# A graph network on one core: edge counts gathered in order of use beside the first attention sum, and read in long runs by the two block sums

## The chip, the cores and the metric

The kernel runs on 1 core of one Trainium2 chip. The metric is the device time of one launch in microseconds (us), the median of several runs.

## The reference

Four graph layers stand one after the other, each followed by a residual sum and a layer norm: `x = layernorm(x + layer(x))`. There are 3125 nodes of 128 features and 103,125 edges, sorted by destination. Cut to what the change is about:

```python
# layer 0: softmax over the edges of a node, weights from a relation's logit
coefs = ex / row_sum[rows];  out0 = relu(segment_sum(coefs[:, None] * x[cols], rows))
# layer 1: two GCN convolutions over the same edges
def gcn_conv(x, edge_index, W, b, n):
    h = x @ W
    norm = dinv[row] * dinv[col]
    return segment_sum(norm[:, None] * h[row], col) + b
h = relu(gcn_conv(x, edge_index, W1, b1, n))
h = relu(gcn_conv(h, edge_index, W2, b2, n))
# layer 2: a matrix per relation type and a weight per edge; layer 3: two layers of typed attention
```

All arithmetic of the segment sums is float32.

## The kernel before

The nodes are laid out as 25 tiles (`NT`) of 125 nodes, padded to 128 partitions. The program is a row of phases. Each phase is a `Phase` with its own buffers and semaphores, and all engines meet at a barrier at its end, so phases never overlap. Nothing schedules the work: each engine runs its own written list of instructions, and semaphores join them.

**Counts.** Layer 1 does not gather edges. It multiplies by a matrix of edge counts: for each pair of a destination tile `t` and a source tile `a` there is a 128x128 float32 square that holds how many edges run from each node of `a` to each node of `t`. There are 25 x 25 = 625 such pairs. The squares are built beside the scatter `scat_d` by `max_blocks_program` (L852). It works through 1432 windows of at most 128 edges, adds up a running square over the windows of one pair, and ACT writes every running square, 8 at a time, to the DRAM array `blocks` (L996). Only the square of a pair's last window is complete. `phase_windows` writes the number of that last window for each pair to the DRAM array `block_last` (L1107), in the order `t * 25 + a`.

**First attention sum** (`phase_sum`, called as `sum0`, L1656). The edges stand in 832 chunks of 128. A group is 8 chunks (`GC`), and `IT` = 52 loop steps hold two groups each, one per buffer `k`. For a group, POOL issues 8 indirect DMAs that gather 128 rows of 512 B each into `ring` (L1696); it waits until PE has used the same buffer two groups earlier (`s_full`). SP loads a broadcast row of destinations (L1707) once DVE has used the last one (`s_turned`). DVE makes the one-hot matrices (L1715, L1722), scales the gathered rows once they have landed (L1757) and adds the results of PE to the accumulator (L1734). ACT computes one exp per group (L1785), PE the matmuls (L1796, L1822). SP has nothing else to do in this phase. `sum3` is the same function without the rows and the exp.

**Block sums** (`phase_block_sum`, L2092, called as `sum1` and `sum2`). For each destination tile `t`, PE adds up 25 matmuls of 128x128x128, one for each source tile `a`, in one PSUM bank, and DVE copies it out. The 25 squares of a tile are loaded from `blocks` into one half of `block_in`, which has two halves; tile `t` waits until tile `t - 2` is summed (`s_sum`). SP loads the squares 0 to 12 and ACT 13 to 24. Each square is a DMA of its own of 64 KB, 128 partitions x 512 B, whose source address comes from a register. The registers of a tile are filled by one TENSOR_LOAD from the SBUF array `last`:

```python
for t in range(NT):
    if t >= 2:
        eng.wait_ge(s_sum, t - 1)
    _, at = nc.values_load_multi_w_load_instructions(last[0:1, t * NT + a0:t * NT + a1], ...)
    for a, v in zip(range(a0, a1), at):
        eng.dma_start(block_in[:, t % 2, a, :], blocks[bass.ds(v, 1), :, :].rearrange(...)).then_inc(s_in[t % 2], 16)
```

PE waits for all 25 squares of a tile at once (`s_in`). Between the two block sums stand a DVE pass, a transpose and the dense part of the layer (`gcn`).

Of the kernel before, what the change touches and what calls it, by code (L numbers as in the profile page):

```python
# [12 lines left out]
P = 128  # L13
# [1642 lines left out]
def phase_sum(nc, S, name, H, records, tile_of, table, field, row_of=None, weight=False):  # L1656
# [6 lines left out]
    with Phase(nc, name) as ph:  # L1663
# [5 lines left out]
        if H:  # L1669
            row = ph.sb("row", [P, 2, GC * P], BF16)  # L1670
            hot_t = ph.sb("hot_t", [P, 2, GC * P], BF16)
            mx_parts = ph.sb("mx_parts", [P, NT, 3, H], BF16)
            rest = ph.sb("rest", [P, NT, H])
            dist = ph.sb("dist", [P, 2, GC, H])
            ps_e = ph.ps("e", [P, 2, 512])
            s_row, s_turned = ([ph.sem(f"{n}{k}") for k in range(2)] for n in ("row", "turned"))
            s_me, s_dist, s_exp, s_split = (ph.sem(n) for n in ("me", "dist", "exp", "split"))
        fields = records[:].bitcast(F32)
# [5 lines left out]
        with nc.Block() as block:  # L1684
# [14 lines left out]
            if H:  # L1699
                @block.sync  # L1700
                def _(sp):
                    @each(sp, IT)
                    def _(i):
                        for k in range(2):
                            if later(i):
                                sp.wait_ge(s_turned[k], i)
                            sp.dma_start(row[:, k, :], row_of[bass.ds((i * 2 + k) * (GC * P), GC * P)].partition_broadcast(P)).then_inc(s_row[k], 16)  # L1707

# [383 lines left out]
def phase_block_sum(nc, S, name, source, table, blocks, last_of):  # L2092

    HALF = 13
    with Phase(nc, name) as ph:
        last = ph.sb("last", [1, NT * NT], I32)
        block_in = ph.sb("block", [P, 2, NT, P])
        ps = ph.ps("ps", [P, 2, 512])
        s_last, s_table, s_sum, s_ev = (ph.sem(n) for n in ("last", "table", "sum", "ev"))
        s_in = [ph.sem(f"in{k}") for k in range(2)]  # L2100
        with nc.Block() as block:

            def fetch(eng, eng_type, a0, a1):
                eng.wait_ge(s_last, 16)
                for t in range(NT):
                    if t >= 2:
                        eng.wait_ge(s_sum, t - 1)
                    _, at = nc.values_load_multi_w_load_instructions(
                        last[0:1, t * NT + a0:t * NT + a1], engines=[eng_type], min_val=0, max_val=NW - 1,
                        skip_runtime_bounds_check_because="the last window of a bucket")  # L2110
                    for a, v in zip(range(a0, a1), at):
                        eng.dma_start(block_in[:, t % 2, a, :], blocks[bass.ds(v, 1), :, :].rearrange("w s d -> s (w d)")).then_inc(s_in[t % 2], 16)

            @block.sync
            def _(sp):
                sp.dma_start(last[:], last_of.unsqueeze(0)).then_inc(s_last, 16)
                fetch(sp, mybir.EngineType.SP, 0, HALF)

            @block.scalar
            def _(act):  # L2120
                fetch(act, mybir.EngineType.Activation, HALF, NT)
# [9 lines left out]
            def _(pe):  # L2131
                pe.wait_ge(s_table, 1)
                for t in range(NT):
                    pe.wait_ge(s_in[t % 2], (t // 2 + 1) * NT * 16)
# [169 lines left out]
def gnn_program(nc, A, out):  # L2304
# [7 lines left out]
    def dram(name, shape, dt=F32):  # L2312
        return nc.dram_tensor(name, shape, dt, kind="Internal").ap()
# [3 lines left out]
    blocks, block_last = dram("blocks", (BI * 4 * WG, P, P)), dram("block_last", (NB,), I32)  # L2317
    chunk_rows = dram("chunk_rows", (NCH, 2 * P))
# [4 lines left out]
    with main:  # L2323
# [12 lines left out]
        with ExitStack() as first:  # L2336
# [34 lines left out]
            phase_sum(nc, S, "sum0", 1, rec_s, tile_s, A["x"], 0, row_s)  # L2371
# [19 lines left out]
        with ExitStack() as gcn:  # L2391
# [3 lines left out]
            phase_block_sum(nc, S, "sum1", S.x, t, blocks, block_last)  # L2395
# [12 lines left out]
            phase_block_sum(nc, S, "sum2", S.h, t, blocks, block_last)  # L2408
# [124 lines left out]
```

## Time and profile before

| | us |
|---|---|
| median of 3 runs | 9964.13 |
| lowest and highest of them | 9955.42, 9973.85 |
| the profiled execution, its own time | 9972.31 |
| span of its trace | 9970.4 |
| POOL busy in the span | 5197.2 (52%) |
| DVE busy | 5997.3 (60%) |
| PE busy | 5593.8 (56%) |
| ACT busy | 2112.3 (21%) |

No engine is busy for more than 60% of the span, and the 16 DMA engines move 98 GB/s on average. The span is a chain of phases with different limits, so each phase has to be read by itself: which engine or queue in it is never waiting, and which wait of the others ends last. The profile names a DMA's issue by the queue of its engine (SPq, ACTq), and the time of a DMA is seen in what waits for it. All stretches below are given in us from the start of the span.

### The profile page before, as it was taken

What the parts mean: (1) busy time and instruction counts of PE and PEld (TensorE: products, weight loads), DVE (VectorE), ACT (ScalarE), POOL (GpSimd) and SP (SyncE); (2) the same over time, 40 slices, a digit from 0 to 9 for tenths busy, and PEclk for the clock granted to TensorE, in tenths of its full rate; (3) what the DMA queues carried; (4) which work ended last, traced back from release to release, by engine and by line L of the source; (5) the groups of instructions that cost most, each with busy time, mean ns of one, the idle gap of its engine ahead of it and who ended that gap; (6) DMA issues with size and microseconds to landing.
All of it is one profiled execution on the core that took longest, in us unless ns stands there. A gap on an engine that the chain in (4) does not pass through costs nothing. (4 is left out here: it accounts for less than half of the span.)

```text
span 9970.4 us, 154434 instructions
## 1 busy us (share of the span) xinstructions
PE 5593.8 (56%) x40227; PEld 4708.8 (47%) x40228; DVE 5997.3 (60%) x16389; ACT 2112.3 (21%) x4125; POOL 5197.2 (52%) x5010
## 2 busy tenths in 40 slices
PE   2664882444444444566333358667774686677754
PEld 1443772222234444565333347355663684466644
DVE  6669995888864544202444432577775525777756
ACT  0120003666630000000000000433332004333320
POOL 0688776777527777000777720077774000677750
PEclk6555555555555556788656579666666896566667
DMA  4001441333312223344211121944443109444430
GB/s 147 21 23 44 142 141 47 85 86 85 93 55 76 76 76 72 112 116 143 64 51 51 52 37 36 395 120 124 123 123 71 24 1 393 140 123 124 123 82 19
DMA packets 775788, 976.42 MB, mean 98 GB/s; under 512 B 230819, under 2 KB 589788, under 8 KB 749508
## 3 DMA queue, kind: packets, MB, share of 16 engines
q0 software_dynamic: 186880, 336.04, 13.5%
q1 hardware_dynamic: 290422, 415.17, 12.3%
q10 hardware_dynamic: 298318, 223.32, 7.7%
q8 instruction: 64, 1.05, 0.0%
q14 instruction: 104, 0.85, 0.0%
HBM read 639.97 MB, written 329.94 MB: 97 GB/s over the span
## 5 line engine op out<-in xcount | busy, mean ns | idle before, releaser
L1376 POOL DMA_INDIRECT att_ring<-kv_rows,rec_d x1664 | 1718.1, 1033 | 1968.4 <-issue 1153.3
L1822 PE MATMUL sum_o<-sum_ring,sum_hot 128*128 128x129 f32 (+1 forms) x3328 | 777.2, 427 | 1260.1 <-DVE sum_ring L1765 695.5
L1822 PEld LDWEIGHTS sum_o<-sum_ring,sum_hot 128*128 128x128 f32 x3328 | 723.3, 330 | 1294.5 <-issue 1294.4
L824 POOL DMA_INDIRECT rec_s_dram<-scat_s_stage,scat_s_slots x806 | 1032.2, 1281 | 550.7 <-DMA scat_s_slots<-slot_s 309.3
L1696 POOL DMA_INDIRECT sum_ring<-rows,rec_d x832 | 798.8, 960 | 991.0 <-ACTq L1684 724.7
L1696 POOL DMA_INDIRECT sum_ring<-in_x,rec_s x832 | 810.2, 974 | 506.8 <-issue 264.6
L1518 PE MATMUL att_o<-att_ring,att_hot 128*128 128x144 f32 x3328 | 811.5, 432 | 373.1 <-DVE acc L1419 373.1
L1518 PEld LDWEIGHTS att_o<-att_ring,att_hot 128*128 128x128 f32 x3328 | 753.7, 315 | 408.5 <-issue 227.4
L824 POOL DMA_INDIRECT rec_d_dram<-scat_d_stage,scat_d_slots x806 | 774.6, 961 | 260.4 <-issue 235.7
L1506 PE MATMUL att_q<-att_q_parts,att_hot_t 128*128 x4992 | 672.0, 263 | 231.5 <-issue 156.7
L1419 DVE TENSOR_TENSOR acc<-acc,att_o 128x144 f32 x1664 | 505.4, 304 | 342.3 <-issue 114.3
L1506 PEld LDWEIGHTS att_q<-att_q_parts,att_hot_t 128*128 128x128 bf16 x4992 | 502.7, 101 | 416.0 <-issue 284.9
L1734 DVE TENSOR_TENSOR acc<-acc,sum_o 128x129 f32 (+1 forms) x1664 | 478.9, 288 | 214.5 <-DVE acc L1734 12.3
L2048 PE MATMUL kqv_ps<-kqv_only,kqv_w 128*128 128x128 f32 x3200 | 505.1, 278 | 91.0 <-DVE kqv_only L2032 49.0
L1043 PE MATMUL scat_d_w<-h 128*128 128x128 bf16 x1440 | 187.1, 311 | 554.3 <-DVE h L902 554.1
L2048 PEld LDWEIGHTS kqv_ps<-kqv_only,kqv_w 128*128 128x128 f32 x3200 | 429.3, 193 | 100.3 <-issue 100.3
L987 ACT ACTIVATE scat_d_gap<-scat_d_col_s,raw 128x128 bf16<-128x128 f32 x1448 | 442.0, 387 | 20.7 <-ACT h L992 10.1
L2138 PE MATMUL sum_ps<-t,sum_block 128*128 128x128 f32 x2500 | 351.2, 310 | 165.7 <-DMA sum_block<-blocks 165.7
L2032 DVE SCALAR_TENSOR_TENSOR kqv_only<-kqv_types,xt 128x128 f32 (+1 forms) x800 | 170.4, 286 | 450.6 <-PE kqv_ps L2048 409.5
L1765 DVE TENSOR_TENSOR sum_ring<-sum_ring,rec_d 128x1024 f32<-128x1024 f32 x104 | 127.5, 1226 | 498.0 <-DMA sum_ring<-rows,rec_d 498.0
L2138 PEld LDWEIGHTS sum_ps<-t,sum_block 128*128 128x128 f32 x2500 | 342.1, 225 | 175.0 <-DMA sum_block<-blocks 143.0
L1043 PEld LDWEIGHTS scat_d_w<-h 128*128 128x128 bf16 x1440 | 144.6, 143 | 583.5 <-DVE acc L925 568.3
(499 smaller groups left out, 11891.8 us busy)
## 6 DMA issues: line engine op xcount, KB each, us to landing
kv_rows<-expkv_out SPq DMA_DIRECT2D x200, 1024.0 KB, 11.2
blocks<-acc ACTq DMA_DIRECT2D x135, 512.0 KB, 3.2
att_row<-row_d SPq DMA_DIRECT2D x208, 256.0 KB
acc<-dst_key ACTq DMA_DIRECT2D x62, 832.0 KB, 6.3
sum_block<-blocks SPq DMA_DIRECT2D x650, 64.0 KB
sum_block<-blocks ACTq DMA_DIRECT2D x600, 64.0 KB
sum_row<-row_s SPq DMA_DIRECT2D x104, 256.0 KB
att_ring<-kv_rows,rec_d POOLq DMA_INDIRECT x1664
```

The source lines that it names most:

```text
L824: pool.indirect_dma_start(records, bass.IndirectOffsetOnAxis(ap=slots[:, k, c:c + 1].bitcast(U32), axis=0), stage[:, k, c, :], None).then_ ...
L987: ab = nc.scalar.activation(gap[:, j, :], col_s[:], ACT.Abs, bias=S.win_s[:, bass.ds(w * WG + j, 1)])
L1043: mm = nc.tensor.matmul(ps_w[:, h, j * P:(j + 1) * P], hot_s[:, u, h * 4 + j, :], hot_d[:, u, h * 4 + j, :], start=True, stop=True)
L1376: pool.indirect_dma_start(ring[:, g % U, c, 0:2 * D], None, table, bass.IndirectOffsetOnAxis(ap=records[:, at, field:field + 1].bitcast(U3 ...
L1419: nc.vector.tensor_tensor(a, a, sums(c).unsqueeze(1), ALU.add).then_inc(s_add, 1)
L1506: mm = nc.tensor.matmul(ps_q[:, k, c * P:(c + 1) * P], hot_t[:, k, c * P:(c + 1) * P], q_parts[:, bass.ds(tiles[c], 1), t, :].rearrange("p ...
L1518: mm = nc.tensor.matmul(sums(c), hot[:, r % 2, c, :], ring[:, r, c, V:V + AW], start=True, stop=True)
L1696: pool.indirect_dma_start(ring[:, k, c, 0:D], None, table, bass.IndirectOffsetOnAxis(ap=records[:, at, field:field + 1].bitcast(U32), axis ...
L1734: nc.vector.tensor_tensor(a, a, sums(k, c).unsqueeze(1), ALU.add).then_inc(s_add[k], 1)
L1822: mm = nc.tensor.matmul(sums(k, c), hot[:, k, c, :], ring[:, k, c, :], start=True, stop=True)
L2048: mm = nc.tensor.matmul(ps[o][:, 0:P], left, right, start=(t == 0), stop=(t == R16 - 1))
L2138: mm = nc.tensor.matmul(ps[:, t % 2, 0:D], block_in[:, t % 2, a, :], table[:, a, :], start=(a == 0), stop=(a == NT - 1))
```

## The change

A new DRAM array `packed` of 128 x 625 x 128 float32 (41 MB) is laid out as [partition, pair, column]. In `sum0`, SP loads `block_last` first. Then, behind each group's row load, it fills 6 registers by one TENSOR_LOAD and issues 6 DMAs from DRAM to DRAM, each of which copies the final square of one pair from `blocks` to its place in `packed`: 64 KB, whose source is contiguous and whose destination is 128 pieces of 512 B, 320,000 B apart. After 104 groups, one copy is left (104 x 6 + 1 = 625). At its end SP waits until all copies have landed. In both block sums the loads of the 13 and 12 squares of a tile become one DMA on each queue, at fixed addresses, with 6656 B and 6144 B in a row for each partition. The array `last` and its loads go from these phases. The bytes that the block sums read are the same.

```diff
--- before.py
+++ after.py
@@ -1653,7 +1653,7 @@
                 ch.link(nc.vector.tensor_tensor(hag[:], hag[:], got[:, :, 0:D], ALU.add))
 
 
-def phase_sum(nc, S, name, H, records, tile_of, table, field, row_of=None, weight=False):
+def phase_sum(nc, S, name, H, records, tile_of, table, field, row_of=None, weight=False, gather_blocks=()):
 
 
 
@@ -1675,6 +1675,10 @@
             ps_e = ph.ps("e", [P, 2, 512])
             s_row, s_turned = ([ph.sem(f"{n}{k}") for k in range(2)] for n in ("row", "turned"))
             s_me, s_dist, s_exp, s_split = (ph.sem(n) for n in ("me", "dist", "exp", "split"))
+        if gather_blocks:
+            blocks, packed, last_of = gather_blocks
+            last = ph.sb("last", [1, NB], I32)
+            s_last, s_packed = ph.sem("last"), ph.sem("packed")
         fields = records[:].bitcast(F32)
 
         def sums(k, c):
@@ -1699,12 +1703,27 @@
             if H:
                 @block.sync
                 def _(sp):
+                    def pack(b, n):
+                        _, at = nc.values_load_multi_w_load_instructions(
+                            last[0:1, bass.ds(b, n)], engines=[mybir.EngineType.SP], min_val=0, max_val=NW - 1,
+                            skip_runtime_bounds_check_because="the last window of a bucket")
+                        for j, v in enumerate(at):
+                            sp.dma_start(packed[:, bass.ds(b + j, 1), :].rearrange("s b d -> s (b d)"),
+                                         blocks[bass.ds(v, 1), :, :].rearrange("w s d -> s (w d)")).then_inc(s_packed, 16)
+
+                    HALF_STEP = NB // IT // 2
+                    sp.dma_start(last[:], last_of.unsqueeze(0)).then_inc(s_last, 16)
+                    sp.wait_ge(s_last, 16)
+
                     @each(sp, IT)
                     def _(i):
                         for k in range(2):
                             if later(i):
                                 sp.wait_ge(s_turned[k], i)
                             sp.dma_start(row[:, k, :], row_of[bass.ds((i * 2 + k) * (GC * P), GC * P)].partition_broadcast(P)).then_inc(s_row[k], 16)
+                            pack((i * 2 + k) * HALF_STEP, HALF_STEP)
+                    pack(IT * 2 * HALF_STEP, NB - IT * 2 * HALF_STEP)
+                    sp.wait_ge(s_packed, NB * 16)
 
             @block.vector
             def _(dve):
@@ -2089,36 +2108,29 @@
                 ch.link(nc.vector.tensor_tensor(m, m, wide(scale[:], K), ALU.mult))
 
 
-def phase_block_sum(nc, S, name, source, table, blocks, last_of):
+def phase_block_sum(nc, S, name, source, table, packed):
 
     HALF = 13
     with Phase(nc, name) as ph:
-        last = ph.sb("last", [1, NT * NT], I32)
         block_in = ph.sb("block", [P, 2, NT, P])
         ps = ph.ps("ps", [P, 2, 512])
-        s_last, s_table, s_sum, s_ev = (ph.sem(n) for n in ("last", "table", "sum", "ev"))
+        s_table, s_sum, s_ev = (ph.sem(n) for n in ("table", "sum", "ev"))
         s_in = [ph.sem(f"in{k}") for k in range(2)]
         with nc.Block() as block:
 
-            def fetch(eng, eng_type, a0, a1):
-                eng.wait_ge(s_last, 16)
+            def fetch(eng, a0, a1):
                 for t in range(NT):
                     if t >= 2:
                         eng.wait_ge(s_sum, t - 1)
-                    _, at = nc.values_load_multi_w_load_instructions(
-                        last[0:1, t * NT + a0:t * NT + a1], engines=[eng_type], min_val=0, max_val=NW - 1,
-                        skip_runtime_bounds_check_because="the last window of a bucket")
-                    for a, v in zip(range(a0, a1), at):
-                        eng.dma_start(block_in[:, t % 2, a, :], blocks[bass.ds(v, 1), :, :].rearrange("w s d -> s (w d)")).then_inc(s_in[t % 2], 16)
+                    eng.dma_start(block_in[:, t % 2, a0:a1, :], packed[:, t * NT + a0:t * NT + a1, :]).then_inc(s_in[t % 2], 16)
 
             @block.sync
             def _(sp):
-                sp.dma_start(last[:], last_of.unsqueeze(0)).then_inc(s_last, 16)
-                fetch(sp, mybir.EngineType.SP, 0, HALF)
+                fetch(sp, 0, HALF)
 
             @block.scalar
             def _(act):
-                fetch(act, mybir.EngineType.Activation, HALF, NT)
+                fetch(act, HALF, NT)
 
             @block.vector
             def _(dve):
@@ -2131,7 +2143,7 @@
             def _(pe):
                 pe.wait_ge(s_table, 1)
                 for t in range(NT):
-                    pe.wait_ge(s_in[t % 2], (t // 2 + 1) * NT * 16)
+                    pe.wait_ge(s_in[t % 2], (t // 2 + 1) * 2 * 16)
                     if t >= 2:
                         pe.wait_ge(s_ev, t - 1)
                     for a in range(NT):
@@ -2315,6 +2327,7 @@
     rec_d_dram, rec_s_dram = dram("rec_d_dram", (NSLOT, RD), I32), dram("rec_s_dram", (NSLOT, RS), I32)
     row_d, row_s = dram("row_d", (NSLOT,), BF16), dram("row_s", (NSLOT,), BF16)
     blocks, block_last = dram("blocks", (BI * 4 * WG, P, P)), dram("block_last", (NB,), I32)
+    packed = dram("packed", (P, NB, P))
     chunk_rows = dram("chunk_rows", (NCH, 2 * P))
     rows8 = dram("rows8", (N_PAD * R8, D))
     kv_rows = dram("kv_rows", (N_PAD * R32, 2 * D))
@@ -2368,7 +2381,7 @@
                 phase_scatter(nc, S, "scat_d", slot_d, pack_d, RD, rec_d_dram, rec_d, [max_blocks_program(nc, S, rec_s, tile_s, blocks)])
 
             phase_rows(nc, S, "rows_s", ((rec_s[:].bitcast(F32)[:, :, 1], row_s, BF16),))
-            phase_sum(nc, S, "sum0", 1, rec_s, tile_s, A["x"], 0, row_s)
+            phase_sum(nc, S, "sum0", 1, rec_s, tile_s, A["x"], 0, row_s, gather_blocks=(blocks, packed, block_last))
 
         def after_attention(dve, ch, y, ph):
             total = ph.sb("total", [P, NT])
@@ -2392,7 +2405,7 @@
             t = sb(gcn, "t", [P, NT, D])
             xt = sb(gcn, "xt1", [P, N_PAD])
             bias = sb(gcn, "b2", [P, D])
-            phase_block_sum(nc, S, "sum1", S.x, t, blocks, block_last)
+            phase_block_sum(nc, S, "sum1", S.x, t, packed)
             with Phase(nc, "self1") as ph:
                 s_dve = ph.sem("dve")
                 with nc.Block() as block:
@@ -2405,7 +2418,7 @@
 
             phase_transpose(nc, S, "tr1", t, xt)
             phase_gcn_dense(nc, S, xt, A["W1"], A["b1"], A["W2"], S.h)
-            phase_block_sum(nc, S, "sum2", S.h, t, blocks, block_last)
+            phase_block_sum(nc, S, "sum2", S.h, t, packed)
 
             def after_gcn(dve, ch, y, ph):
                 ch.link(nc.vector.tensor_tensor(t[:], t[:], S.acc[:, :, 0:D], ALU.add))
```

The order of instructions on SP's queue shows both places. A name in brackets is the semaphore's as first allocated; it is used again under that name by later phases. First, the start of the first block sum on SP. Before, these rows open the phase, the last two are followed by 12 more such pairs, and then the next TENSOR_LOAD:

```order
L2116 DMA sum_last<-block_last 1x625
L2108 TENSOR_LOAD sum_last [waits const_iota]
L2112 ISA
L2112 DMA sum_block<-blocks 128x128
L2112 ISA
```

Now the whole phase on SP is this, from the branch that enters it to the one that enters the next phase:

```order
L2127 UNCONDITIONAL_BRANCH [waits barrier_Pool_Activation_PE_DVE_SP_release]
L2125 DMA sum_block<-packed 128x1664 x2
L2125 DMA sum_block<-packed 128x1664 [waits const_ident] x23
L2119 UNCONDITIONAL_BRANCH
L2167 UNCONDITIONAL_BRANCH [waits barrier_Pool_Activation_PE_DVE_SP_release]
L2169 DMA gcn_w<-in_W 128x256
L2170 DMA gcn_w<-in_W 128x2x128
```

The 25 TENSOR_LOADs and 325 addressed loads of one block sum on SP have become 25 loads with fixed addresses, with the wait for tile `t - 2` from the third on. ACT's queue changes in the same way, with 12 squares in place of 13.

Second, SP in the first attention sum. Before, this is all of it:

```order
L1707 DMA sum_row<-row_s 128x1024 x2
L95 UNCONDITIONAL_BRANCH
L1707 ISA [waits scat_s_bk_masked]
L1707 DMA sum_row<-row_s 128x1024
L1707 ISA [waits scat_s_bk_ahead]
L1707 DMA sum_row<-row_s 128x1024
L95 REGISTER_ALU
L95 COMPARE_AND_BRANCH
```

Now a group of the loop stands as follows; the last two rows are followed by 5 more such pairs, and then by the next group's wait:

```order
L95 UNCONDITIONAL_BRANCH
L1723 ISA [waits scat_s_bk_masked]
L1723 DMA sum_row<-row_s 128x1024
L1707 ISA
L1707 TENSOR_LOAD sum_last
L1711 ISA
L1711 DMA packed<-blocks 128x128
```

The row load keeps its place right behind the wait for DVE, and a TENSOR_LOAD and six copies now stand between it and the wait of the next group.

## Rows read from the trace of the kernel before

**Rows 1.** Busy time by stretch: first attention sum, first block sum, typed matmuls, table writing.
```profile
core 0: us, PE busy (x) PEld busy (x) DVE busy (x) ACT busy (x) POOL busy (x), PEclk, DMA share, GB/s
2906.00:3998.00 1092.00, 516.14 (x4160) 486.99 (x4160) 537.04 (x1254) 22.99 (x105) 810.24 (x832) 0.59 0.29 75
4072.00:4326.00 254.00, 174.84 (x1250) 170.30 (x1250) 10.79 (x26) 0.00 (x0) 0.00 (x0) 0.83 0.57 163
5950.00:6100.00 150.00, 139.29 (x1219) 137.07 (x1220) 43.66 (x205) 7.39 (x37) 0.00 (x0) 1.00 0.00 0
...
6300.00:6400.00 100.00, 68.28 (x632) 42.75 (x624) 52.29 (x83) 42.03 (x79) 0.00 (x0) 0.67 1.01 419
```

**Rows 2.** Who waited in the first block sum, 4072 to 4326 us.
```profile
PE sum_ps L2138 <- DMA sum_block<-blocks: 82.6, 24, 17.5
```

**Rows 3.** SP's queue in the first block sum: timeline, TENSOR_LOADs (ns min/median/max), its waits.
```profile
4072.27 0.23 SPq L2116 DMA_DIRECT2D sum_last<-block_last  x1
4074.92 7.02 SPq L2112 DMA_DIRECT2D sum_block<-blocks  x13
...
4084.83 6.53 SPq L2112 DMA_DIRECT2D sum_block<-blocks  x13
...
L2108 SPq TENSOR_LOAD <-sum_last x50: 965/2667/2687, 4073.5 to 4631.0; - x50
...
SPq L2108 <- PE sum_ps L2138: 11.4, 12, 1.9
```

**Rows 4.** Timeline of PE's tiles in the first block sum, its first to last end.
```profile
4085.12 7.29 PE L2138 MATMUL sum_ps<-t,sum_block 128*128 128x128 f32 x50 [17.47 <-DMA sum_block<-blocks]
...
4124.00 8.30 PE L2138 MATMUL sum_ps<-t,sum_block 128*128 128x128 f32 x50 [5.06 <-DMA sum_block<-blocks]
...
4222.53 5.85 PE L2138 MATMUL sum_ps<-t,sum_block 128*128 128x128 f32 x50 [1.89 <-DMA sum_block<-blocks]
...
4325.13 0.29 DVE L2128 COPY acc<-sum_ps 128x128 f32<-128x128 f32 x1 [5.29 <-PE sum_ps L2138]
```

**Rows 5.** Loads and writes of long runs: page's issues, SP's waits and the `rec_d` stretch, 2666 to 2674.3.
```profile
blocks<-acc ACTq DMA_DIRECT2D x135, 512.0 KB, 3.2
...
acc<-dst_key ACTq DMA_DIRECT2D x62, 832.0 KB, 6.3
...
SPq L814 <- DMA rec_d<-rec_d_dram: 8.1, 1, 8.1
...
q1 hardware_dynamic: 144, 2.13, 73.6%
```

**Rows 6.** Timeline: the second block sum's first issue and last copy.
```profile
4392.71 0.30 SPq L2116 DMA_DIRECT2D sum_last<-block_last  x1
...
4650.99 0.29 DVE L2128 COPY acc<-sum_ps 128x128 f32<-128x128 f32 x1 [12.31 <-PE sum_ps L2138]
```

**Rows 7.** POOL's gathers of the first attention sum: ns min/median/max, the wait for PE.
```profile
L1696 POOL DMA_INDIRECT sum_ring<-in_x,rec_s x832: 940/944/1998, 2906.0 to 3980.9; - x167
...
  PE sum_o L1822: 0.9, 3
```

**Rows 8.** Page: groups of POOL's instructions; and the DMA queues of 1700 to 2600 us.
```profile
L824 POOL DMA_INDIRECT rec_d_dram<-scat_d_stage,scat_d_slots x806 | 774.6, 961 | 260.4 <-issue 235.7
...
L1376 POOL DMA_INDIRECT att_ring<-kv_rows,rec_d x1664 | 1718.1, 1033 | 1968.4 <-issue 1153.3
...
q10 hardware_dynamic: 144415, 72.82, 29.6%
```

**Rows 9.** Timeline of one group of the first attention sum.
```profile
3309.32 0.94 POOL L1696 DMA_INDIRECT sum_ring<-in_x,rec_s  x1 [0.30 <-issue]
...
3311.82 1.26 DVE L1757 TENSOR_TENSOR sum_ring<-sum_ring 128x1024 f32<-128x1024 f32 x1 [3.71 <-DMA sum_ring<-in_x,rec_s]
...
3313.32 3.71 PE L1822 MATMUL sum_o<-sum_ring,sum_hot 128*128 128x129 f32 x16 [4.98 <-DVE sum_ring L1757]
...
3320.56 0.94 POOL L1696 DMA_INDIRECT sum_ring<-in_x,rec_s  x1 [0.30 <-issue]
```

## The prediction

> **What bounds the kernel now.** I read the busy time by stage first, to see which engine each stage that the change touches is short of. The change touches two kinds of stage: the first attention sum, 2906 to 3998 us, and the two block sums, 4072 to 4326 us [rows 1] and from 4392 us on [rows 6]. In the first, POOL is busy 810 of 1092 us and the 16 DMA engines 0.29; in the first block sum PE is busy 175 of 254 us, nobody is full, and the DMA engines stand at 0.57.
>
> Then the list of waits of a block sum, for who is late: PE waits for `sum_block` 24 times, 82.6 us in the first one alone [rows 2]. Is it the bytes or the issue? The DMA share of 0.57 says it isn't the bytes. In the timeline of SP's queue, 13 block loads come in a run of 6.53 to 7.02 us, the runs start 9.9 us apart, and between two runs stands a TENSOR_LOAD of 2.667 us median [rows 3]. A run is 12 steps and one issue of some 0.3 us: (6.53 - 0.3)/12 = 0.52 us a step. So 13 x 0.52 + 2.67 = 9.4 us per tile is what SP needs merely to hand out its half, and it waited for PE just 11.4 us in that whole sum [rows 3]. The tiles take (4325.1 - 4085.1)/25 = 9.6 us each [rows 4]. **The block sums are bound by the issue of 625 small loads, each with an address out of a register.** ACT does the same for the other 12 columns.
>
> PE's own 25 matmuls of a tile take 5.85 us after a wait of 1.89 us and 8.30 us after one of 5.06 [rows 4]; the granted clock is 0.83 on average over the stage [rows 1], so it goes to the lower of its two levels at times. A long stretch of the same float32 matmuls at 93% busy had 1.00 for 150 us [rows 1], so a PE that is kept fed should stay at 5.85.
>
> **The change, part by part.**
>
> *Block sums.* Per tile 13 loads, 13 address registers and one TENSOR_LOAD on SP, and 12 and one on ACT, become one load on each queue, of 128 runs of 6656 and 6144 B. Issue falls from 9.4 us to some 0.3. What is late next is the fetch itself: with two buffers, the load of tile t is issued when tile t-2 is summed. Let F be that time until the data has landed and the signal seen. Then a tile takes P = the larger of 5.85 + 0.15 and (F + 0.15 + 5.85)/2. F has no row of its own. From below: a 512 KB write lands 3.2 us after its issue [rows 5]; at the 419 GB/s that writes of long runs reach [rows 1] its data are 1.25 us, so 1.95 are fixed; with 1.64 MB at the same 419 GB/s = 3.9 and 0.1 for the signal F = 5.9, P = 6.0. From above: 832 KB, in 128 runs of 6656 B, took 6.3 us from issue to landing [rows 5], which is half a tile; the other half, at the pace of `rec_d` (2.13 MB, waited for 8.1 us [rows 5], 263 GB/s), adds 3.0: F = 9.3, P = 7.65. I take F = 6.6, nearer the low end, by the row that is nearest in size: 1.64/2.13 of 8.1 us is 6.2, and issue and signal add 0.4. **P = 6.3 us.**
> One whole sum is then F 6.6 + a first tile at the low clock 7.4 (7.29 before [rows 4]) + 24 x 6.3 = 165.2 us. Before, from the first issue to the last PE end, it is 4325.1 - 4072.3 = 252.8 and 4651.0 - 4392.7 = 258.3 [rows 3, 4, 6]; the load of `last` and the wait for it go in this too. Gain 87.6 + 93.1 = **181 us** (low end: 5.9 + 7.4 + 144 = 157.3, gain 196; high end: 9.3 + 8 + 183.6 = 200.9, gain 109). If packets cost as before, the engines would need 0.57 x 9.7 = 5.5 us a tile, still under PE's 5.85.
> The Trainium skill, "DMA: Bandwidth & Descriptors", section "Anatomy of one DMA", fits a DMA as 2.0 us + bytes/436e3; an estimate by it is 5.8 us for 1.64 MB, P = 6.0 and a gain of 196 us, at the low end of the range by rows. No row here has that shape.
>
> *First attention sum: SP.* Its queue held 104 row loads and slept between. It now issues, per group of 8 gathers, one row, one TENSOR_LOAD of 6 values and 6 copies: 0.4 + at most 2.67 + 6 x 0.52 = 6.2 us by the block sum's rows [rows 3]. POOL takes 8 x (0.944 + 0.30) = 10.0 us for a group [rows 7, 9], so SP keeps up. The row of a group goes out ahead of its copies and is wanted two groups later, so no row comes late but the first two: the load of `last` with its wait and TENSOR_LOAD was 2.65 us before (4072.27 to 4074.92 [rows 3]), and 6 copies stand ahead of the second row as well. That shifts the first exp by 1 to 2 us, and the 3.5 us that each group has to spare (below) take it in. Cost 0. The last copies go out before 3955, the stage ends at 3998: the added wait is over by then.
>
> *First attention sum: POOL's gathers.* The stage runs at POOL's pace: it waited for PE 0.9 us in all [rows 7]. Copies can hurt it in two ways. (a) Each gather instruction gets longer. Nearest row: the scatter of `rec_d_dram`, beside block writes in 512 B packets that hold the DMA engines for 29.6% of the time, took 961 ns mean [rows 8]; the stage itself has 810.24/832 = 974 [rows 1]. Farthest: attention, whose gathers fetch rows twice as long, 1033 ns [rows 8]. So 0 to 832 x 59 ns = 49 us; a gain has no reason here. I take 5 us, nearest the 512 B row. (b) Gathers land later. Now the scaling on DVE begins 1.56 us after a group's last gather (3310.26 to 3311.82), PE is through at 3317.03, and POOL comes back to that buffer at 3320.56: 3.5 us to spare [rows 9]. The copies are 6 x 8 packets per DMA engine and group. A 512 B packet cost 0.296 x 900 us x 16/144415 = 29.5 ns writing to DRAM [rows 8]; with DRAM at both ends I take up to 60. That is 1.4 to 2.9 us in a group of 10.0 us, beside 2.9 of today: share 0.43 to 0.58, and a gather, of one packet per engine, waits a packet or two. Cost 0, covered by the 3.5 us.
>
> **Sum.** Profiled execution 9972.3 us (span 9970.4) - 181 + 5 = 9796. Its own time stands 8.2 us above the median of the three runs, 9964.1, so the median comes to **9788 us**.
>
> **Rivals.**
> 1. *The fetch becomes the bound.* F at its high end or PE at the lower clock, because each tile still waits. For: two buffers only, and 8.3 us for a tile after a long wait [rows 4]. Against: waits of up to 1.9 us left 5.85. F at 9.3 gives 9964 - 109 + 5 = 9860; every tile at 8.3 gives 2 x (6.6 + 25 x 8.3) = 428 against 511, gain 83, 9886.
> 2. *The gathers pay.* POOL at attention's 1033 ns: +49, 9832. For: single gathers of the stage already take up to 2.0 us against a median of 0.944 [rows 7], so something holds them up now and then. Against: 961 ns beside block writes.
> 3. *A gather's signal is held back by the copies' writes to DRAM.* A 512 KB write lands in 3.2 us [rows 5]. With one outstanding the lag is 1.6 + 3.2 = 4.8, just inside 1.6 + 3.5 = 5.1; with two it is 8.0, 2.9 us late for each pair of groups: 52 x 2.9 = 151 us, 9939. The Trainium skill, same page, section "Why a DMA increments its semaphore by 16 and not by 1", has such a rule: the increment lands only after every earlier write of that DMA engine, across its queues. The trace before, where writes to DRAM never stand beside these gathers, can't show it.
> 4. *Slower than before: the copies saturate the DMA engines.* A packet from DRAM to DRAM, in 128 pieces 320,000 B apart, costs N ns; a group is then 2.9 + 0.048 N us. Above N = 148 the group leaves 10.0 us, at N = 184 the whole gain is gone; at 200 it is 12.5 us, 104 x 2.5 = 260, 9964 - 181 + 260 = 10043. Against: 29.5 ns where one side is DRAM, and 60 if the sides add up.
> 5. *It does not free the issue:* PE stays at 9.6 us a tile for a reason that I have not seen. Then 9969.
>
> **Chances.** Forecast 0.70; rival 1 0.11; 2 0.08; 3 0.04; 4 0.04; 5 0.03. A measurement of this kernel can tell about 0.2%, 20 us, from no change. Faster: forecast, 1, 2 and 3 = 0.93; same: 0.03; slower: 0.04. Range: from 9764 (low F and no cost at POOL give 9964 - 196 = 9768) to 9870, which takes in F at its high end (9860) and POOL at attention's pace (9832); beyond it lie the low clock, rivals 3 to 5 and some doubt on F, near 0.2.
>
> **What would show it.** Right: `sum_block` loads, 50 each on SP and ACT; tiles 6.0 to 6.8 us apart at 5.85 us of PE, granted clock over 0.95 in both block sums, DMA near 260 GB/s; the first attention sum still 1092 +- 10 us with its gathers at 974 to 985 ns mean, and DVE still starting to scale 1.5 to 2 us after a group's last gather [rows 9]. Wrong: a lag of over 5 us from last gather to scaling, POOL waiting for PE, gathers over 1000 ns, DMA share over 0.9 there, or PE waits over 2 us a tile.

## The result, and the profile after

The changed kernel takes 9786.5 us (median, 9784.2 to 9789.5), the kernel before 9964.0 in the same comparison: ratio 0.9822, 95% interval [0.9805, 0.9839]. A second comparison on another occasion (e12 below) gave 9785.3 us, 0.9816 [0.9803, 0.9830]. The prediction was 9788 us.

The profiled spans are 9970.4 and 9782.3 us, 188.1 apart. Read along the barriers between the phases, the difference stands in three places. The first block sum begins 11.6 us earlier (4060.69 for 4072.27 us), so that much came from what lies ahead of it. It takes 167.1 us for 252.8, and the second 167.4 for 258.3; between the two sums and behind them nothing changed by more than a microsecond. The busy time by stretch of the changed kernel, for the first attention sum and both block sums (of the kernel before, the first two are in [rows 1], the ends of the third in [rows 6]):

```profile
core 0: us, PE busy (x) PEld busy (x) DVE busy (x) ACT busy (x) POOL busy (x), PEclk, DMA share, GB/s
2907.00:3988.00 1081.00, 516.46 (x4160) 487.07 (x4160) 533.99 (x1254) 23.00 (x105) 797.58 (x832) 0.58 0.42 114
4060.00:4228.00 168.00, 146.08 (x1250) 143.18 (x1250) 10.67 (x26) 0.00 (x0) 0.00 (x0) 0.96 0.68 245
4294.00:4463.00 169.00, 146.58 (x1250) 143.68 (x1250) 11.02 (x27) 0.00 (x0) 0.00 (x0) 0.97 0.68 243
```

PE's granted clock went from 0.83 to 0.96 in the block sums: it no longer waits up to 5.5 us between two tiles, but 2.3 at most. A tile takes 5.75 to 5.85 us in the timeline now, the first one apart; before, many took 7.3 to 8.8. DMA moves 243 to 245 GB/s there for 163 before, at a share of 0.68 for 0.57. In the first attention sum the share rose from 0.29 to 0.42 with the copies.

The tiles of the first block sum, in the timeline: SP's first issue, a pair of tiles, the next pair, the last tile and DVE's last copies of both sums.

```profile
4060.69 40.12 SPq L2125 DMA_DIRECT2D sum_block<-packed  x7
4067.40 13.76 PE L2150 MATMUL sum_ps<-t,sum_block 128*128 128x128 f32 x100 [11.34 <-DMA sum_block<-packed]
4082.32 11.43 PE L2150 MATMUL sum_ps<-t,sum_block 128*128 128x128 f32 x100 [1.16 <-DMA sum_block<-packed]
...
4227.81 0.29 DVE L2140 COPY acc<-sum_ps 128x128 f32<-128x128 f32 x1 [6.72 <-PE sum_ps L2150]
...
4462.31 0.29 DVE L2140 COPY acc<-sum_ps 128x128 f32<-128x128 f32 x1 [6.66 <-PE sum_ps L2150]
```

From the first matmul to the last it is (4227.8 - 4067.4)/25 = 6.4 us a tile, 9.6 before [rows 4]. The tiles come in pairs: two run back to back in 11.43 us, and then PE waits 1.16 us. Why 1.16 shows in SP's queue. The load of tile 2 goes out the moment tile 0 is summed:

```profile
4075.60 12.92 SPq L2125 DMA_DIRECT2D sum_block<-packed  x3
```

Its matmuls start at 4082.32, so the fetch takes 6.7 us, over a microsecond longer than the 5.6 us of the tile that covers it. This is all that PE waited for data in the first sum, 11.3 us of it before the first tile:

```profile
PE sum_ps L2150 <- DMA sum_block<-packed: 25.6, 15, 11.3
```

In the first attention sum the copies left next to no mark on the engines. These are POOL's gathers (the page's line):

```profile
L1700 POOL DMA_INDIRECT sum_ring<-in_x,rec_s x832 | 797.6, 959 | 507.8 <-issue 265.1
```

What DVE and POOL waited for in the stage; the first row is of the kernel before:

```profile
DVE sum_ring L1757 <- DMA sum_ring<-in_x,rec_s: 441.4, 104, 7.5
...
DVE sum_ring L1776 <- DMA sum_ring<-in_x,rec_s: 429.0, 104, 7.4
POOL sum_ring L1700 <- PE sum_o L1841: 1.5, 5, 0.3
```

And SP's own waits:

```profile
SPq L1723 <- DVE sum_hot_t L1741: 331.4, 96, 5.3
SPq L1688 <- PEq L1688: 41.6, 1, 41.6
SPq L1688 <- DMA packed<-blocks: 1.8, 1, 1.8
```

A gather takes 959 ns for 974 before [rows 1]; POOL waited for PE 1.5 us in all, for 0.9 [rows 7]; DVE's wait for gathered rows is 429.0 us, for 441.4. SP still waits for DVE 96 times, 331.4 us: some 3.4 us of each group are left over. The final wait of SP for the last copies cost 1.8 us, while it would have waited 41.6 us for the barrier anyway. The timeline of one group shows that the scaling on DVE starts 1.7 us after a group's last gather (issued at 3312.50, over at 3313.4), 1.56 before [rows 9], and what SP issues meanwhile. Over all 104 groups the median of this lag is 1.70 us for 1.58 before. It is 1.60 to 1.62 in the three runs below without copies in this stage, and 1.70 or 1.71 in every run with single copies, so the copies do hold the gathered rows up, by 0.1 us. The rows:

```profile
3312.50 0.94 POOL L1700 DMA_INDIRECT sum_ring<-in_x,rec_s  x1 [0.30 <-issue]
...
3315.17 1.23 DVE L1776 TENSOR_TENSOR sum_ring<-sum_ring 128x1024 f32<-128x1024 f32 x1 [3.97 <-DMA sum_ring<-in_x,rec_s]
...
3318.19 0.34 SPq L1723 DMA_DIRECT2D sum_row<-row_s  x1
...
3320.23 4.50 SPq L1711 DMA_DIRECT2D packed<-blocks  x6
```

SP's instructions of the copies (ns min/median/max), over the whole stage:

```profile
L1707 SPq TENSOR_LOAD <-sum_last x105: 293/961/1305, 2907.9 to 3942.7; - x105
...
L1711 SPq FUSED_REGOPS  x625: 37/64/79, 2908.9 to 3943.1; - x157
L1711 SPq DMA_DIRECT2D packed<-blocks x625: 432/522/646, 2909.1 to 3943.2; - x157
```

The DMA queue of SP (packets, MB, share of 16 engines) and the number of copies, 2950 to 3900 us:

```profile
q1 hardware_dynamic: 94373, 61.34, 21.5%
packed<-blocks SPq DMA_DIRECT2D x564, 64.0 KB
```

Six copies take 4.5 to 4.7 us, 0.78 each: the issue itself is 522 ns here, and the registers of two dynamic addresses come on top. The 564 copies of this window are 72,192 packets of 512 B. Without the rows' 7.9% (the share of the queue before, in 2906 to 3998 us), 13.6% of 950 us x 16 / 72,192 = 28.6 ns a packet. The queue also holds some 16 packets more for each copy, whose time is counted in.

### The profile page after: what moved, and what is told of

Read it like the earlier page. It is cut to its first block and busy times, and to the rows that moved or that the text cites. A ratio compares the mean times of both kernels' runs of the same rounds, so it can differ in the third digit from the quotient of the medians.

```text
span 9782.3 us, 153379 instructions
## 1 busy us (share of the span) xinstructions
PE 5540.4 (57%) x40227; PEld 4658.9 (48%) x40228; DVE 5991.8 (61%) x16389; ACT 2111.6 (22%) x4125; POOL 5183.9 (53%) x5010
## 3 DMA queue, kind: packets, MB, share of 16 engines
q0 software_dynamic: 186880, 336.04, 13.6%
## 5 line engine op out<-in xcount | busy, mean ns | idle before, releaser
L1958 DVE COPY expkv_out<-expkv_ps 128x512 f32<-128x512 f32 x400 | 257.1, 686 | 236.0 <-DMA kv_rows<-expkv_out 206.8
L1776 DVE TENSOR_TENSOR sum_ring<-sum_ring 128x1024 f32<-128x1024 f32 x104 | 127.7, 1228 | 429.0 <-DMA sum_ring<-in_x,rec_s 429.0
```

Source lines behind the costliest of these rows:

```text
L1958: copy(out[:, r, :, :, j * K:(j + 1) * K].rearrange("p t z o -> p z t o"), ps[:, w % 2, j, :].rearrange("p (z t o) -> p z t o", z=2, o=K)) ...
```

## The experiments

A tile's time is that of the first block sum, first to last matmul, over 25; it is 9.60 us before and 6.41 after. The medians of e1 to e4, of e5 to e8 and of e9 to e12 come from three comparisons apart, so the ratios are the surer column. e10, and e3 below, add up other squares than the final ones. e1 and e8 differ from their neighbours in one thing more than the table says: they read `packed`, where the pieces of a square stand 320,000 B apart, while before, e2, e7, e9 and e10 read squares of 64 KB in one piece. No run takes the two apart.

| | buffers | loads a tile | address | runs | us a tile | median us | ratio to before |
|---|---|---|---|---|---|---|---|
| before | 2 | 25 | register, TENSOR_LOAD a tile | 512 B | 9.60 | 9964.0 | 1 |
| e1 | 2 | 25 | fixed | 512 B | 8.06 | 9875.3 | 0.9905 [0.9889, 0.9922] |
| e2 | 2 | 2 | fixed | 512 B | 7.39 | 9841.9 | 0.9875 [0.9858, 0.9891] |
| changed | 2 | 2 | fixed | 6.6 KB | 6.41 | 9786.5 | 0.9822 [0.9805, 0.9839] |
| e7 | 3 | 25 | register, TENSOR_LOAD a tile | 512 B | 9.34 | 9944.3 | 0.9974 [0.9964, 0.9984] |
| e10 | 3 | 25 | register, one TENSOR_LOAD | 512 B | 7.18 | 9841.8 | 0.9875 [0.9860, 0.9890] |
| e8 | 3 | 25 | fixed | 512 B | 6.56 | 9795.2 | 0.9823 [0.9807, 0.9839] |
| e9 | 3 | 2 | fixed | 512 B | 5.70 | 9754.6 | 0.9785 [0.9770, 0.9800] |
| e4 | 3 | 2 | fixed | 6.6 KB | 5.68 | 9748.1 | 0.9779 [0.9763, 0.9796] |

### e1: one by one again, at fixed addresses

```diff
-                    eng.dma_start(block_in[:, t % 2, a0:a1, :], packed[:, t * NT + a0:t * NT + a1, :]).then_inc(s_in[t % 2], 16)
+                    for a in range(a0, a1):
+                        eng.dma_start(block_in[:, t % 2, a, :], packed[:, t * NT + a, :]).then_inc(s_in[t % 2], 16)
```

PE counts 25 loads a tile again in place of 2.

> The changed kernel, but its block sums load the 625 squares from the packed array one by one again, 13 on SP and 12 on ACT a tile, at fixed addresses: no TENSOR_LOAD, no address register. Theory A (the time was the issue of loads that each take a register, and the TENSOR_LOAD ahead of them): a step falls from 0.52 to some 0.38 us, 13 steps are 4.9 us, F = 7.0 us, a tile 6.5 to 6.9 us: 9790 to 9810 us. Theory B (the long runs of 6.6 KB made the gain, small packets are slow to move): the tile stays near 9.6 us, 9930 to 9970 us.

Measured 9875.3 us, 8.06 us a tile: between the theories. SP's loads, ns min/median/max:

```profile
L2126 SPq DMA_DIRECT2D sum_block<-packed x650: 323/432/1672, 4063.0 to 4544.0; - x163
```

The stretch of the first block sum, columns as above:

```profile
4072.00:4273.00 201.00, 158.71 (x1248) 155.67 (x1249) 6.99 (x24) 0.00 (x0) 0.00 (x0) 0.92 0.69 195
```

Back to back, a fixed DMA's issue takes 432 ns at the median, not the 333 of a load with a register, so the step fell only from 0.52 to 0.47 us. 13 x 0.47 = 6.1 us of issue, plus the 2.3 to 3.1 us from SP's last issue to PE's start where PE waits (by the timeline), make F about 9 us. PE's granted clock is 0.92, and the tile after a wait mostly takes 7.5 us. Registers and TENSOR_LOADs are 1.5 of the 3.2 us that the change saves a tile, and the rest needed the long loads, or something that they stand for.

### e2 and e3: short runs, and no copies

```diff
-    packed = dram("packed", (P, NB, P))
+    packed = dram("packed", (NB, P, P))
-                    eng.dma_start(block_in[:, t % 2, a0:a1, :], packed[:, t * NT + a0:t * NT + a1, :]).then_inc(s_in[t % 2], 16)
+                    eng.dma_start(block_in[:, t % 2, a0:a1, :], packed[t * NT + a0:t * NT + a1, :, :].rearrange("b s d -> s b d")).then_inc(s_in[t % 2], 16)
```

The destination of each copy follows the new layout.

> The changed kernel, but the packed array is laid out square by square, so the one load per queue and tile is of 512 B pieces, and the copy of a square is contiguous on both sides. Theory A: the DMA engines need 200 x 27.8 ns = 5.6 us a tile for such packets, F = 7.6 us, a tile 6.8 us: 9800 to 9815 us. Theory B: near 9.6 us a tile, 9930 to 9970 us.

Measured 9841.9 us, 7.39 us a tile. One DMA a queue, but 512 B at a time, gives back 55 us of the changed kernel's gain. The first fetch, from issue to PE's first matmul, takes 9.2 us in place of 6.7. Theory A had the size of the term too small, theory B fell.

e3 takes `gather_blocks` out of the call of the first attention sum and hands `blocks` to the block sums in place of `packed`.

> As e2, but nothing is copied: the first attention sum is that of before, and the block sums load the squares 0 to 624 of the array of running squares by their place, so they add up wrong counts. Theory A (the copies cost the first attention sum nothing): within 10 us of e2, and that stage takes 1075 to 1092 us in both. Theory C (they cost something that lies hidden in the gain, through POOL's gathers): 20 to 50 us less than e2.

Measured 9844.0 us beside e2's 9841.9 on the same chip. So 41 MB of copies, read and written, cost this kernel nothing that can be measured. The gathers agree. The page's line of e2:

```profile
L1700 POOL DMA_INDIRECT sum_ring<-in_x,rec_s x832 | 800.8, 962 | 509.2 <-issue 265.1
```

And of e3:

```profile
L1700 POOL DMA_INDIRECT sum_ring<-in_x,rec_s x832 | 801.8, 964 | 508.2 <-issue 264.2
```

### e4: three buffers

```diff
-                    if t >= 2:
-                        eng.wait_ge(s_sum, t - 1)
+                    if t >= 3:
+                        eng.wait_ge(s_sum, t - 2)
```

and `t % 3` for `block_in` and `s_in`, with PE's count to match.

> The changed kernel with three halves of block_in in place of two, so that the load of tile t waits for tile t-3. Theory A (the next bound is the fetch of 6.6 us behind a buffer that comes free late): PE's waits between tiles go, a tile takes 5.85 to 5.95 us in place of 6.4, 50 x 0.5 = 25 us less than the changed kernel: 9755 to 9770 us. Theory D (the waits are the DMA engines' own pace, or PE's): 9780 to 9790 us.

Measured 9748.1 us, 38 us under the changed kernel, more than forecast: PE runs 1250 instructions without a gap, and the 25 tiles are 142 us. PE in the timeline:

```profile
4064.39 142.07 PE L2150 MATMUL sum_ps<-t,sum_block 128*128 128x128 f32 x1250 [11.27 <-DMA sum_block<-packed]
```

The same stretch by busy time:

```profile
4064.00:4206.00 142.00, 141.62 (x1248) 141.65 (x1249) 7.01 (x24) 0.00 (x0) 0.00 (x0) 0.98 0.76 276
```

### e5: a TENSOR_LOAD that wasn't one

```diff
+                    nc.values_load_multi_w_load_instructions(
+                        last[0:1, t * NT + a0:t * NT + a1], engines=[eng_type], ...)
                     eng.dma_start(block_in[:, t % 2, a0:a1, :], packed[:, t * NT + a0:t * NT + a1, :]).then_inc(s_in[t % 2], 16)
```

> The changed kernel with the TENSOR_LOAD of a tile's 13 and 12 addresses put back on both queues, behind the wait for tile t-2 and ahead of the one long load, which doesn't use them. Theory A (time that a queue spends between the free buffer and the load is the time of the tile): F grows by 2.67 us, a tile from 6.4 to 7.7 us, or to 8.5 where PE's clock falls in the longer waits: 9850 to 9890 us. Theory D (a queue's own time is hidden behind the transfers): 9785 to 9795 us.

Measured 9788.4 us, and this says nothing: nobody used the loaded values, and the built program has no such TENSOR_LOAD in the block sums. It is the changed kernel once more, but for the load of `last`, which puts the first fetch of each sum off by 1.0 to 1.3 us. e10 asks the question in another way.

### e6: every copy twice

```diff
+                            sp.dma_start(packed2[:, bass.ds(b + j, 1), :].rearrange("s b d -> s (b d)"),
+                                         blocks[bass.ds(v, 1), :, :].rearrange("w s d -> s (w d)")).then_inc(s_packed, 16)
```

> The changed kernel with every copy made twice, the second into an array that nobody reads: SP issues 12 copies a group. Theory A (the copies have room: 28.6 ns a packet, DMA share 0.42): SP needs 0.4 + some 2 + 12 x 0.6 = 9.6 us of POOL's 10.0, the share rises to 0.55, the first attention sum stays within 0 to 50 us of its 1081: 9786 to 9840 us. Theory E (the DMA engines or the signals are near their limit): POOL waits for PE, the scaling starts 3 us and more after the last gather, 9900 us and more.

Measured 9862.4 us, 76 above the changed kernel: more than A gave it, less than E. The waits of the stage tell which resource gave way:

```profile
DVE sum_hot_t L1743 <- DMA sum_row<-row_s: 386.6, 103, 9.9
...
POOL sum_ring L1700 <- PE sum_o L1843: 61.4, 43, 2.8
...
DVE sum_ring L1778 <- DMA sum_ring<-in_x,rec_s: 6.8, 3, 4.4
```

The stage by busy time:

```profile
2909.00:4050.00 1141.00, 711.21 (x4144) 613.11 (x4144) 538.41 (x1237) 23.14 (x105) 816.69 (x832) 0.57 0.53 143
```

SP's DMA queue, as above:

```profile
q1 hardware_dynamic: 163929, 91.98, 33.8%
packed<-blocks SPq DMA_DIRECT2D x1051, 64.0 KB
```

DVE waits 103 times, 386.6 us, for the broadcast row that SP loads ahead of its copies, and SP has no wait for DVE left at all. SP's queue is full: twelve copies with their registers, the row and the TENSOR_LOAD of a group are over POOL's 10.0 us, and a group takes 10.9. The DMA engines stand at 0.53. E's signs both came, POOL's wait for PE (61.4 us) and a late scaling (4.7 us after a group's last gather at the median), but not from E's cause: DVE waited for gathered rows 3 times, 6.8 us in all, as they had landed before SP's broadcast row did. So the resource that limits such copies here is the issuing queue, neither the DMA engines nor the signals of the gathers.

### e7, e8, e10, e9: the same four steps behind three buffers

e7 is the kernel before with `t % 3` and the wait of e4. e8 is e1 with them, e9 is e2 with them. e10 is e7 with this:

```diff
-                    _, at = nc.values_load_multi_w_load_instructions(last[0:1, t * NT + a0:t * NT + a1], ...)
-                    for a, v in zip(range(a0, a1), at):
-                        eng.dma_start(block_in[:, t % 3, a, :], blocks[bass.ds(v, 1), :, :]...)
+                    for a in range(a0, a1):
+                        eng.dma_start(block_in[:, t % 3, a, :], blocks[bass.ds(first + (t * NT + a), 1), :, :]...)
```

> The kernel before with three halves of block_in. Theory A (13 x 0.52 + 2.67 = 9.4 us of issue per tile is the bound, not when a buffer comes free): tiles 9.4 to 9.6 us apart, 9945 to 9965 us. Theory F (the wait was the latency behind two buffers, which long runs only shorten): 6 to 7.5 us a tile, 9810 to 9870 us.

> e1, the small loads at fixed addresses, with three halves of block_in. In e1 a DMA's issue took 0.43 us and a step 0.47, so a queue needs 13 x 0.47 = 6.1 us a tile, yet a tile took 8.1. Theory A' (those 2 us were the landing behind the last issue and PE's lower clock): with a third buffer a tile takes 6.2 to 6.5 us, as in the changed kernel: 9780 to 9800 us. Theory B (small packets are slow to move): 8 us a tile, 9865 to 9880 us.

> e7, the kernel before with three halves of block_in, but with one TENSOR_LOAD of one value at the start of a block sum in place of one per tile; each load's address is that register plus a constant, so the sums read other squares than the final ones. It stands between e7 (9.3 us a tile) and e8 (6.5 us, fixed addresses). Theory A'' (the TENSOR_LOAD is most of it, 2.67 us, and a register costs 0.05 us a load): 13 x 0.52 = 6.8 us a tile, 9805 to 9820 us. Theory H (a load whose address is in a register is itself slow to run behind others): near 9 us a tile, 9920 to 9945 us.

> e2, one load per queue and tile in 512 B pieces, with three halves of block_in. In e2 a 512 B packet took 30.9 ns, so a tile's 200 per DMA engine are 6.2 us. Theory A' (behind three buffers only the DMA engines' own time is left): tiles 6.2 to 6.4 us apart, 9770 to 9790 us. Theory G (run length no longer matters at all once the latency is covered): 5.7 us, 9745 to 9755 us. Theory B (small packets keep their cost whatever the buffers): 7.3 us as in e2, 9835 to 9845 us.

e7 measured 9944.3 us, 9.34 us a tile: 13 x 0.52 + 2.67 = 9.4, as theory A has it to within 0.1 us. A third buffer alone is worth 0.26%. SP waited for PE no more than this in the whole first sum, and in those of e10 and e8 not once:

```profile
SPq L2108 <- PE sum_ps L2138: 9.0, 8, 2.4
```

e10 measured 9841.8 us and 7.18 us a tile. It is slower than forecast by 0.4 us a tile, but far from H: one TENSOR_LOAD a tile costs 9.34 - 7.18 = 2.2 us. e8 measured 9795.2 us, 6.56 us: a register per load costs the remaining 0.6, which is 13 x (0.52 - 0.47). e9 measured 9754.6 us, 5.70 us: theory G, which I had not favoured. Behind the first tile PE never waits. The first block sum of e7 by busy time:

```profile
4081.00:4314.00 233.00, 174.49 (x1249) 170.11 (x1250) 6.99 (x24) 0.00 (x0) 0.00 (x0) 0.86 0.60 170
```

Of e10:

```profile
4077.00:4256.00 179.00, 155.45 (x1247) 152.41 (x1248) 7.00 (x24) 0.00 (x0) 0.00 (x0) 0.93 0.78 220
```

Of e8:

```profile
4072.00:4235.00 163.00, 146.34 (x1245) 142.36 (x1246) 6.99 (x24) 0.00 (x0) 0.00 (x0) 0.99 0.85 240
```

Of e9:

```profile
4071.00:4214.00 143.00, 142.40 (x1250) 142.24 (x1250) 7.04 (x25) 0.00 (x0) 0.00 (x0) 0.98 1.07 273
```

PE's granted clock goes 0.86, 0.93, 0.99, 0.98, and PE is busy 174 of 233 us in the first against 142 of 143 in the last. The DMA share of the last is 1.07, with packets of 512 B, where e4's is 0.76 with long ones. Both feed PE. A share over 1 can only come about where the records of an engine's packets overlap, so the share doesn't say how full the engines are.

### e11 and e12: size of the lead

> e4 again, beside the changed kernel on the same chip, for the size of its lead. Theory A (PE never waits between tiles): 35 to 42 us under the changed kernel. Theory D (the first look at it was luck): under 20 us.

> The changed kernel again, beside e11 and the kernel before. 9780 to 9792 us by all theories.

Side by side on one chip, five rounds each: 9748.4 and 9785.3 us, 0.9777 [0.9764, 0.9790] and 0.9816 [0.9803, 0.9830] of the kernel before. The third buffer is worth 37 us on top of the change.

e9 ran on that chip too, and is 6 us behind e11. That is the first fetch of the two sums, which no buffer covers. The first issue and PE's first matmuls of e9:

```profile
4062.07 5.88 SPq L2125 DMA_DIRECT2D sum_block<-packed  x3
...
4071.50 2.90 PE L2150 MATMUL sum_ps<-t,sum_block 128*128 128x128 f32 x12 [14.07 <-DMA sum_block<-packed]
```

Of e11:

```profile
4066.51 1.32 SPq L2125 DMA_DIRECT2D sum_block<-packed  x3
...
4073.27 2.05 PE L2150 MATMUL sum_ps<-t,sum_block 128*128 128x128 f32 x8 [11.40 <-DMA sum_block<-packed]
```

With 512 B at a time the fetch takes 9.4 us in place of 6.8, here and in the second sum.

## Why the prediction came out

**Block sums, -181 us forecast, -176.6 measured** (85.7 + 90.9). F was 6.6 and is 6.7; the first tile took some 8.2 for 7.4 (13.76 us for the first pair less one of 5.6); P was 6.3 and is 6.3 ((167.1 - 6.7 - 8.2)/24; the table's 6.4 has the first tile in it). That F came so close is luck in part: it was one row scaled down by bytes, its fixed part too, between ends of 5.9 and 9.3. The low end also took the 512 KB write for one of long runs, while its packets are of 512 B [rows 8]: at their 29.5 ns its data are 1.9 us and not 1.25, which makes that F 5.3 and leaves P at 6.0. The Trainium skill's fit in "DMA: Bandwidth & Descriptors", section "Anatomy of one DMA", is one for a DMA that GpSimd issues, and these come from SP and ACT. What the prediction estimated by it, 5.8 us for the transfer, P = 6.0 and a gain of 196, was too good: the measured 6.7 includes issue, signal and PE's start, and the measurement decides.

**That the issue was the bound** is shown by e7: with a buffer more and nothing else, the tile stays within 0.1 us of the 9.4 that steps and TENSOR_LOAD add up to, and SP hardly waits. But the prediction blamed "625 small loads, each with an address out of a register". Of the 2.8 us between e7 and e8, the TENSOR_LOAD is 2.2, and the registers, with the other place in DRAM that e8 reads from, 0.6.

**Where the gain comes from depends on the buffers**, which the prediction did not say. With two of them, all that stands between a free buffer and landed data counts: TENSOR_LOAD and registers 1.5 us a tile, 25 DMAs in place of 2 0.7, short runs 1.0. With three, run length is worth nothing a tile (5.70 and 5.68) and some 6 us in the whole, for the two first fetches. Short packets still take longer to land, but PE no longer sees it.

**SP in the first attention sum, cost 0 forecast, none measured**, but the term was mis-sized: a copy's step is 0.78 us, not 0.52, since the issue is 522 ns with DRAM at both ends. A group needs 10.2 - 331.4/96 = 6.8 us of SP, for the 6.2 forecast, and no more only because a TENSOR_LOAD of six values was shorter than its bound. e6 shows where that ends.

**POOL's gathers, +5 us forecast, -11.6 measured ahead of the first block sum. This step missed, in sign.** With it went two of the signs: gathers of 974 to 985 ns, which are 959, and a stage of 1092 +- 10 us, which is 1081. "A gain has no reason here" took the mean of one profile, 974 ns, for what a gather costs without copies. The other kernels without copies in that stage have 964 (e3), 965 (e10) and 969 (e7, whose first attention sum is that of before); the nine profiles with single copies lie at 957 to 964, and e6 with double ones at 982. The median gather takes 944 ns in all of them, and the means differ by a few slow ones: 28 gathers of over 1.2 us before, 20 to 25 in e3, e7 and e10, 14 to 22 in the nine. So half of the 15 ns looks like how one profile fell. Whether the copies shorten a gather by the other 6 ns or so, 5 us in all, is not shown: the two sets of means touch, no run gives a cause, and e2 and e3 differ by 2 us in the whole.

**The median's agreement to 2 us** is luck in part. The profiled spans are 188.1 us apart, the medians 177.5: the profiled execution before stood 8.3 us above its median, that of the changed kernel 2.3 below. The block sums' 176.6 leave about 1 us of the medians' gain to all the rest. So the block sums gave 4 us less than forecast and the gathers cost some 6 less, and these two misses cancel.

**A packet from DRAM to DRAM** costs 28.6 ns, and not up to 60: the two sides don't add up. That takes rival 4 away; even e6 with twice the copies reached a share of 0.53. **Rival 3**, a gather's signal held back by the copies' writes, is not seen: the lag rose by 0.1 us, and not by 3.2. The rule of the Trainium skill that the prediction named, by which a semaphore's increment lands only after every earlier write of its DMA engine, across its queues, stands in the same page's section "Queues, rings and completion order". The trace neither bears it out nor goes against it: a lag longer by 0.1 us can be that rule with writes that land soon, or the one or two packets that a gather waits for. **Rival 1** was the nearest to come true: PE still waits 0.6 us a tile ((25.6 - 11.3)/24), and e1 and e2 show what its lower clock adds once the waits grow. Rivals 2 and 5 did not come.

## What to carry to other kernels

Divide the time of a stage by its tiles and add up what one queue issues per tile, step by step, TENSOR_LOADs first: if the two agree, as 9.4 and 9.6 us did here, the loads are issue-bound whatever their bytes, and moving addressing to a phase whose queue is idle costs nothing until that queue is full. Then ask what covers the latency of a load: with two buffers every microsecond between "free" and "landed" is paid in part, and a third buffer, a few lines of code and 12.8 KB more of each partition, gave another 0.4% and left run length to count in the first fetch alone. With it, 25 small loads at fixed addresses are as fast as the changed kernel with its two long ones (e8, 0.9823 and 0.9822 of the kernel before). On the kernel before, that same third buffer gave 0.26%: the order in which one removes bounds decides what each removal seems worth.

## What the runs showed of the hardware

- Back to back, a load from DRAM with a fixed address had a longer issue than one with a register, 432 ns against 333 at the median (e1, before), and the step from one to the next was hardly shorter, 0.47 us against 0.52. In DRAM the pieces of the first stand 320,000 B apart, those of the second in one row.
- The issue of a DMA from DRAM to DRAM took 522 ns, against 333 for a block's load to SBUF. With the copy's destination in one piece it was 521 (e2).
- A TENSOR_LOAD of 13 values took 2.67 us at the median, one of 6 values 0.96.
- A tile's 1.64 MB took 6.6 to 7.0 us from the first issue to PE's first matmul in runs of 6.6 KB (changed kernel, e4, e11, e12), and 9.2 to 9.4 us in runs of 512 B (e2, e9). Three buffers hid the difference behind tiles of 5.7 us.
- 512 B packets from DRAM to DRAM, into pieces 320,000 B apart, took 28.6 ns each by the share of the queue, no more than 512 B packets written to DRAM from SBUF (29.5).
- 41 MB of such copies beside indirect gathers put the landing of the gathered rows off by 0.1 us, and moved neither the gathers' duration by much (964 ns without, 962 with, e3 and e2) nor the time of the kernel (9844.0 and 9841.9 us).
